# Cross-attention and a four-expert FFN on eight cores: a longer opening burst, two filler products, and another order of the last steps

**Profile.** How to read it: one execution, slowest core, us unless ns; L and a number is a source line. 1 busy time by engine, 2 the same in 40 slices (tenths; PEclk the granted TensorE clock), 3 DMA queues, 4 the chain that set the end, 5 groups by cost and what they waited for, 6 DMA issues and landing times.

```text
span 135.0 us, 3211 instructions; the slowest of 8 cores (132.2 to 135.0 us)
## 1 busy us (share of the span) xinstructions
PE 126.6 (94%) x1095; PEld 118.8 (88%) x1095; DVE 100.6 (74%) x286; ACT 114.3 (85%) x250; POOL 99.6 (74%) x74
## 2 busy tenths in 40 slices
PE   7699599999889999999999999999999999999990
PEld 5488477877589999999999989999999999999980
DVE  1378999996645898886776389788776786966772
ACT  4447999994569999999999499999999999999550
POOL 3436599994309999989988389999987899898100
PEclk9999999999999999999999999999999999999999
DMA  5639930143200767676359987676876677200001
GB/s 98 157 90 263 322 137 5 37 134 96 90 5 5 193 158 212 204 186 199 116 98 208 295 291 229 194 199 160 217 204 173 199 182 191 80 0 0 5 0 39
DMA packets 8800, 19.14 MB, mean 142 GB/s; under 512 B 1224, under 2 KB 3024, under 8 KB 8784
## 3 DMA queue, kind: packets, MB, share of 16 engines
q1 hardware_dynamic: 8784, 18.94, 50.8%
HBM read 18.80 MB, written 0.14 MB: 140 GB/s over the span
## 4 chain that ended last, share of the span: by engine, by line
PE 71%; DMA 12%; DVE 5%; POOL 4%; ACT 3%; issue 2%; SPq 1%; ACTq 0%; DVEq 0%
PE bank L904 12%; PE bank L907 12%; PE bank L905 12%; DMA wraw<-in_wpair 7%; PE bank L931 6%; PE bank L924 5%; PE bank L925 5%; PE bank L785 5%; PE bank L801 3%; PE bank L723 3%; POOL wlo L289 3%; PE bank L773 3%; DMA shares<-mixT 3%; DMA ctx_sb<-in_ctxT 2%; DVE bank L524 2%
## 5 line engine op out<-in xcount | busy, mean ns | idle before, releaser
L289 POOL TENSOR_TENSOR wlo<-wraw,whi 128x768 fp32r<-128x768 f32 (+1 forms) x44 | 80.8, 1841 | 13.4 <-ACT whi L424 12.2
L673 DVE SCALAR_TENSOR_TENSOR bank<-bank,wbias,gact 128x256 f32<-128x256 f32 x84 | 37.3, 488 | 21.9 <-ACT gact L402 21.9
L904 PE MATMUL bank<-xhi,whi 128*128 128x256 f32 x172 | 48.8, 284 | 0.7 <-ACT xhi L367 0.4
L907 PE MATMUL bank<-xlo,whi 128*128 128x256 f32 x172 | 48.3, 281 | 0.0
L905 PE MATMUL bank<-xhi,wlo 128*128 128x256 f32 x172 | 48.3, 281 | 0.0
L402 ACT ACTIVATE gact<-bank,wbias 128x256 f32<-128x256 f32 x88 | 37.6, 491 | 4.1 <-PE bank L907 3.0
L424 ACT ACTIVATE whi<-wraw 128x768 fp32r<-128x768 f32 (+1 forms) x41 | 35.5, 866 | 1.8 <-DMA wraw<-in_wpair 1.8
L904 PEld LDWEIGHTS bank<-xhi,whi 128*128 128x128 f32 x172 | 32.4, 188 | 1.1 <-ACT xhi L367 0.6
L907 PEld LDWEIGHTS bank<-xlo,whi 128*128 128x128 f32 x172 | 32.6, 189 | 0.0
L905 PEld LDWEIGHTS bank<-xhi,wlo 128*128 128x128 f32 x172 | 32.3, 188 | 0.0
L690 DVE TENSOR_TENSOR hlo<-bank,hhi 128x512 fp32r<-128x512 f32 x40 | 27.3, 683 | 0.2
(11 more groups left out here) (123 smaller groups left out, 136.6 us busy)
## 6 DMA issues: line engine op xcount, KB each, us to landing
wraw<-in_wpair SPq DMA_DIRECT2D x40, 384.0 KB, 4.1
wraw<-in_wlast SPq DMA_DIRECT2D x4, 320.0 KB, 3.8
mixb<-shares SPq DMA_DIRECT2D x1, 512.0 KB, 8.0
mask_sb<-in_mask SPq DMA_DIRECT2D x2, 128.0 KB, 3.6
x<-in_x SPq DMA_DIRECT2D x1, 128.0 KB, 2.1
w<-in_wts SPq DMA_DIRECT2D x1, 128.0 KB, 2.2
ctx_sb<-in_ctxT SPq DMA_DIRECT2D x1, 128.0 KB, 3.3
w<-in_wts SPq DMA_DIRECT2D x2, 64.0 KB, 5.4
```

The lines of the kernel that those rows point to most:

```text
L289: pool.tensor_tensor(lo[:, 0:w], raw[:, 0:w], hi[:, 0:w].bitcast(F32), ALU.subtract).then_inc(s_w, 1)
L673: ins = dve.scalar_tensor_tensor(out=dst, in0=src, scalar=bias, in1=gate, op0=ALU.add, op1=ALU.mult)
L904: pe.matmul(dst, hi, xhi[:, :], start=True, stop=False)
L907: return pe.matmul(dst, hi, xlo[:, :], start=False, stop=True)
```

**Starting point.**

- time, median of 3 runs: 137.2 us (137.09 to 137.66)
- the profiled execution's own time: 136.88 us
- its span on the slowest core (core 4): 135.0 us
- span of the eight cores: 132.2 to 135.0 us
- PE busy: 126.6 us (94% of the span)
- ACT busy: 114.3 us (85%)
- DVE busy: 100.6 us (74%)
- POOL busy: 99.6 us (74%)

**Computes.**

```python
h = layernorm(x)
q, k, v = h @ wq.T + bq, ctx @ wk.T + bk, ctx @ wv.T + bv      # split in 16 heads
p = softmax(where(mask == 0, -inf, q @ k.T / sqrt(8)))
x = x + (p @ v) @ wo.T + bo
h = layernorm(x)
top, idx = top_k(h @ router_w, 2)
share = sum(one_hot(idx, 4) * softmax(top)[..., None], -2)
hidden[e] = silu(h @ gate_w[e] + gate_b[e]) * (h @ up_w[e] + up_b[e])
x = x + sum_e (hidden[e] @ down_w[e] + down_b[e]) * share[..., e]
```

**Change tried.** The opening burst has 20 products instead of 14. A new count, `GAP_WARM` = 1, adds a single product of the same kind at two places of the opening, into a PSUM bank (bank 1) that the scores use later. The loop over the expert steps calls no `down` after the last two steps, 42 and 43; the loop behind it runs five downs, 39 to 43, instead of three, 41 to 43.

```diff
--- before.py
+++ after.py
@@ -39,7 +39,7 @@
 
 PROJ = [(1, 0), (1, 1), (0, 0), (0, 1), (1, 2), (0, 2), (1, 3), (0, 3)]
 DIRECT = 2
-FRONT_WARM, EARLY_WARM, TAIL_WARM = 14, 2, 8
+FRONT_WARM, GAP_WARM, EARLY_WARM, TAIL_WARM = 20, 1, 2, 8
 
 
 C_ID, C_LO, C_HEAD, C_GE, C_GT, C_N = 0, P, P + 2, P + 6, P + 22, P + 38
@@ -124,7 +124,7 @@
 
         ptb = [[bank[0], bank[1]] if u == UNITS - 1 else [bank[4], bank[5]] for u in range(UNITS)]
         ovb, misc = [bank[6], bank[7]], bank[7]
-        xnT_bank, v_bank, warm_bank = bank[4], bank[3], bank[4]
+        xnT_bank, v_bank, warm_bank, idle_bank = bank[4], bank[3], bank[4], bank[1]
         late_bank = bank[6][:, S:S + P]
         inverse_bank, value_bank = bank[3], [bank[4], bank[0]]
         o_bank, oT_bank, wo_bank = ovb, ovb, [bank[2], bank[5]]
@@ -741,6 +741,7 @@
             pe.wait_ge(s_cst, 16)
             transpose_xn(0)
             project(*PROJ[1])
+            keep_warm(GAP_WARM, idle_bank)
             pe.wait_ge(s_xnT, 1)
             transpose_xn(1)
             pe.wait_ge(s_wqk, 2)
@@ -965,9 +967,9 @@
                     route()
                 if m == PAIRS:
                     transpose_shares()
-                if m >= LAG:
+                if LAG <= m < STEPS - 2:
                     down(m - LAG)
-            for m in range(STEPS - LAG, STEPS):
+            for m in range(STEPS - LAG - 2, STEPS):
                 down(m)
```

**Forecast.** The slowest core sets the time, TensorE bounding its expert part: core 4's 135.0 us less 1.55 (opening) and 0.30 (end) gives 133.15 us span, 135.35 us as median, put at 135.5 us. Range 134.7 to 136.6 us.

**Outcome.** The edit saved 1.2% of the run time.

The changed kernel took 136.0 us, the median of four runs (135.22, 135.69, 136.31 and 148.78 us); the kernel before took 137.22 us beside it. In the run of 148.78 us four cores stood at a granted clock of 0.82 to 0.91; cores disturbed in that way are left out of every mean span here, and executions with such a core out of every ratio. The ratio is 0.988, 95% interval 0.984 to 0.993: faster by 1.6 us.

The account below looks back on a forecast made before the run.

Parts of the forecast that it names:

- the likeliest case: Whole kernel: both the opening and the end gain, 135.5 us, own range 134.8 to 136.1 us; chance 0.78.
- The burst: Opening: clock rises at 6.0 us, moving core 4's landmark, VectorE's first score reduction, from 11.03 to 9.48 us.
- it is not delayed, and the idle 1.13 us is gone: Core 4's opening: 20 zero products end by 5.15 us, the first projection still starts at 5.18 us.
- under 0.3 us idle: Sign in the opening: the burst of 20 reaches the first projection with less than 0.3 us of idle time.
- below 9.9 us on the slowest core: Sign in the opening: VectorE's first score reduction stands below 9.9 us on the slowest core.
- set the rise at the same distance behind its beginning: Opening: clock rises 4.8 to 5.0 us after TensorE's unbroken run begins at 0.88 us, so 5.7 to 5.9 us.
- The single products: Two opening gaps: about 0.05 us cost at the upper clock level, 0.43 us together at the lower.
- The end: Last expert steps: gate/up products of step 43 run ahead of step 39's down products; gain 0.30 us, bounds 0 to 0.5.
- VectorE's product starts at 127.87 + 0.68: End: VectorE's product for step 43 starts at 128.55 us instead of 128.85 us, 0.30 us earlier.
- B: Rival, opening: on at least one core the clock still rises at 10 us; 137.3 us, chance 0.09.
- D: Rival, middle: SyncE's wait for the shares' write takes over, deciding from 5.5 us; 137.9 us at 6.2 us, chance 0.05.
- C: Rival, opening: the worst core's clock rises late, at 8 to 9 us; 136.3 us, chance 0.08.

Follow-up runs that it names:

- end-only kernel: Only the order of the last steps changed against the kernel before, opening of 14 zero products and no single ones; ratio 0.998.
- late weights: Changed kernel with the projections' weights loaded behind the first mask tile: 137.5 us, 1.008 with 20 zero products; 136.08 us, 0.994 with 27.
- early bias: Changed kernel with the value bias loaded ahead of the second mask tile instead of behind it; ratio 0.996.
- late-bias kernel: Changed kernel with the value bias loaded behind the first two weight loads instead of ahead of them; ratio 1.028.

**Why the prediction was right, and where not.**

**The sum.** 135.5 us were forecast, 136.0 us measured, a repeat gave 135.2 us: the range held, and the likeliest case is what happened on most cores. That the numbers lie so close is in part luck. Core 4's span was forecast at 133.15 us and measured 133.3 us, but from two misses that cancel: its landmark came 0.71 us later than forecast, and the way from there to the end was 123.11 us instead of 123.97 - 0.30 = 123.67 us. Of these 0.56 us, 0.3 us is the wait of the earlier trace rows, which did not come back on this core, and 0.08 us the larger gain at the end; the rest is not placed by any row. And the time was then set by core 2, which the sum does not hold.

**The burst.** Right in kind: on all cores of the profile after, the clock rises in the burst or in the first two projections, by 6.4 us at the latest (6.0 us was taken), and the burst alone carries most of the gain (-1.00 of -1.25 us on the mean span). The term was mis-sized: core 4's landmark was to move by 1.55 us to 9.48 us, and moved by 0.84 us to 10.19 us. The step that failed is "it is not delayed, and the idle 1.13 us is gone": it took the landing of the context, 5.18 us, from one execution. In the execution after, it landed at 5.8 us on core 4, and on five cores an input came after the burst. That put core 4's first transpose at 6.46 us instead of 6.08 us, 0.38 of the 0.71 us; the other 0.33 us is the values' start, for whose weights the spacing taken from core 3 has no wait. Of the signs, "under 0.3 us idle" failed on five cores (0.43 to 1.02 us), and "below 9.9 us on the slowest core" by 0.29 us; pairs of 0.60 us before the fourth projection and landmarks within 1 us (0.87 us) held.

**When the clock rises.** The step "set the rise at the same distance behind its beginning", 4.8 to 5.0 us, came from one core. Estimated from their mixed rows, the other late cores of the profile before (5, 1 and 0) rose about 4.0, 4.2 and 4.6 us behind the start of their run, and after the change the rise came about 3.3 us (core 6) to 5.5 us (core 0) behind 0.88 us; that 6.0 us lay inside is partly luck. Nor is an unbroken run needed. Before the change, cores 7 and 1 ran the same burst of 3.17 us, all of it at the lower level. Their first pairs behind it, core 7 and then core 1:

```profile
4.92 0.67 PE L723 MATMUL bank<-ctx_sb,wqk 128*128 128x256 f32 x2 [0.88 <-ACT wqk L318]
...
4.97 1.19 PE L723 MATMUL bank<-ctx_sb,wqk 128*128 128x256 f32 x2 [0.92 <-DMA ctx_sb<-in_ctxT]
```

Core 7 was at the upper level, core 1 was not, with nearly the same burst and the same pause. Cores 2 and 6 were up as well, behind pauses of 1.25 and 1.42 us. So the longer burst makes a late rise rarer, as the experiments show; what settles it on a single core these rows do not tell.

**The rise as a lasting state.** The prediction let the clock rise once and stay. The end-only kernel, the late weights and core 2 after the change show that it can fall again behind pauses of 1.36 to 2.19 us. The Trainium skill, page "TensorE: Matmul & The Clock Gate", section "HAM oscillation — how this bites in real kernels", describes that waits between groups of products drop the clock, so that the next group starts slow. The trace agrees that the level falls behind a wait (0.50 in core 2's stretch of 16 to 18 us); it differs in that the first products behind the wait still ran at the upper level, on core 2 from 12.50 to about 15.3 us, with the second pause between.

**What is late next.** The prediction named none but the shares' write. In the profiled execution it was the value bias on core 2, and with the clock behind it 2.1 us. Had it not come, the slowest core would have been core 6 with 133.8 us, 0.7 us less. The term was missing from the sum; it struck one core in this profile and none in the repeat's, where the longest wait for the bias was 0.16 us.

**The single products.** Counted at 0.05 us at the upper level: on the mean span nothing can be measured of them, alone (+0.15 ± 0.3 us) or taken away (-1.21 against -1.25 us). The price at the lower level, 0.43 us, stands in the rows of the kernel that has them alone (0.21 and 0.22 us on core 1); what they cost the whole span is not resolved.

**The end.** Right in mechanism, a quarter too small: 0.30 us forecast, 0.39 us in the rows, 0.43 ± 0.22 us alone. The step "VectorE's product starts at 127.87 + 0.68" put one record behind the other; it starts 128.31 - 127.71 = 0.60 us behind the start of the low part, 0.08 us before that record's listed end. TensorE's wait for the low part of step 42 is gone, as forecast.

**The rivals.** B came true on single cores (core 7 of the kernel with the early bias), not as a rule. D's mechanism was there, 0.5 us on core 6, far from the point where it decides. C, a rise at 8 to 9 us, was not seen in either profile of the changed kernel.

**What to carry to other kernels.**

Where the slowest of eight cores is the time, shorten the worst opening and then look at once for the input that lands next: a gain ahead of a load can move the wait to it, and a load moved forward makes the one behind it later, as the mask tile behind the early bias. Filler products should reach from the engine's first free moment to the landing of its inputs and stop there: with too few, single cores were late (14, and 20 with late weights), too many hold the first real product back (0.29 us on the mean span for six more). Where between 20 and 26 the best count lies was not measured. A term read from one execution's landing times needs a range, since the landing moved by 0.6 us between two.

**What the runs showed of the hardware.**

- The column of the granted clock reads 1.00 before the first rise, while products take twice their time (core 7: pairs of 1.06 us in a stretch that reads 1.00); a later fall does show, as 0.50. Before the first rise only the durations tell.
- Before the change, cores 2, 6 and 7 ran a burst of 3.17 us wholly at 1.2 GHz and stood at 2.4 GHz at their first product behind the pause: the clock rose at the end of the burst or while TensorE stood idle.
- The clock can fall to 1.2 GHz after TensorE has resumed from its pause: on core 1 of the end-only kernel it resumed at 5.70 us, pairs ran at full speed at first and at half from about 7.1 us (a mean of 0.78 over 6 to 8 us, between 1.00 and 0.50, makes 0.88 us at the lower level). On core 4 of the late-bias kernel it fell within the pause of 2.98 us: the stretch of 13.5 to 14.0 us reads 0.86, TensorE resumed at 14.07 us, and its first pair took 0.80 us. Pauses of 1.50 to 1.78 us elsewhere left the clock untouched. What decides between these stays open.
- A 64 KB load spread over all partitions took 4.4 to 7.9 us from issue to landing on eight cores that issued it at the same 4.05 to 4.07 us.
